# VectorE's order in a fused attention and feed-forward kernel: one LayerNorm 1 statistics step behind the output normalisation, one query padding one step earlier

### What is the reference?

```python
def attn(x):                       # x: layernorm of the input
    q, k, v = split(x @ W_qkv + b_qkv)
    a = softmax(where(fenwick_mask(T), q @ k.T * Dh ** -0.5, -inf))
    return (a @ v) @ W_proj + b_proj

def ffn(x):
    s = x @ Win + bin_                                # 64 numbers per row
    h = relu(s[..., None] * W1 + b1)                  # 64 x 16
    g = einsum('btmh,mh->btm', h, W2) + b2
    return g @ Wout + bout

x = x + attn(layernorm(x))
x = x + ffn(layernorm(x))
```

### What does the change do?

Three moves in program order; no arithmetic is added or removed.

- The LayerNorm 1 statistics of the second tile of chunk n+2 go on VectorE from step 9, behind that step's mask, to step 10, behind the output normalisation and that step's mask.
- The padding of the queries of the second tile of chunk n+1 goes on VectorE from step 0 of that chunk, behind its first mask, to the end of step 15 of chunk n.
- On ScalarE the LayerNorm 1 reciprocal deviation for chunk n+2 goes from step 10 to step 11, behind the exponential of the far scores.

```diff
@@ VectorE
-                    if s == 0:
-                        if n:
-                            pad_q(TPC * n + 1)
-                        if prev:
-                            ln2_norm(TPC * (n - 1))
+                    if s == 0 and prev:
+                        ln2_norm(TPC * (n - 1))
@@
-                    if s in (7, 9) and ahead:
-                        ln1_stats(n + 2, (7, 9).index(s))
+                    if s in (7, 10) and ahead:
+                        ln1_stats(n + 2, (7, 10).index(s))
@@
                     if s in (13, 14):
                         resid1(TPC * n, s - 13)
+                    if s == 15 and nxt:
+                        pad_q(TPC * (n + 1) + 1)
@@ ScalarE
-                    if s == 10:
+                    if s == 10 and nxt and n:
+                        v_copy(n + 1, 0)
+                    if s == 11 and nxt:
+                        far_exp(TPC * (n + 1))
                         if ahead:
                             ln1_rstd(n + 2)
-                        if nxt and n:
-                            v_copy(n + 1, 0)
-                    if s == 11 and nxt:
-                        far_exp(TPC * (n + 1))
                         if n:
                             v_copy(n + 1, 1)
```

### What did one profiled run look like?

How to read it: one execution, slowest core, us unless ns; L and a number is a source line. 1 busy time by engine, 2 the same in 40 slices (tenths; PEclk the granted TensorE clock), 3 DMA queues, 4 the chain that set the end, 5 groups by cost and what they waited for, 6 DMA issues and landing times.

```text
span 722.2 us, 17673 instructions; the slowest of 8 cores (719.9 to 722.2 us)
## 1 busy us (share of the span) xinstructions
PE 639.0 (88%) x5598; PEld 448.1 (62%) x5660; DVE 513.1 (71%) x868; ACT 378.2 (52%) x873; POOL 340.7 (47%) x477
## 2 busy tenths in 40 slices
PE   1699679999999999998999999999999999998574
PEld 0584356676767676675766676676757676675342
DVE  4310677777787878888776767776777978877764
ACT  2344335656565554656464664656564654656262
POOL 3000192524266685758581131624255785756740
PEclk9999799999999999999999999999999999999786
DMA  8999341342534243254524342342445163220321
GB/s 180 165 163 151 120 59 32 57 136 44 147 60 131 47 100 107 44 146 46 146 50 129 74 126 66 77 114 49 143 60 147 31 107 99 61 74 17 102 73 74
DMA packets 110504, 67.82 MB, mean 94 GB/s; under 512 B 97679, under 2 KB 97807, under 8 KB 110416
## 3 DMA queue, kind: packets, MB, share of 16 engines
q1 hardware_dynamic: 104688, 57.71, 33.2%
q0 software_dynamic: 5728, 8.98, 8.5%
HBM read 35.29 MB, written 16.78 MB: 72 GB/s over the span
## 4 chain that ended last, share of the span: by engine, by line
PE 55%; DVE 23%; issue 11%; ACT 7%; DMA 3%; DVEq 1%; ACTq 0%; SPq 0%
PE p_job L797 21%; PE p_job L888 10%; PE p_job L813 8%; PE p_sc L828 5%; DVE s_obuf L438 4%; DVE s_bs L382 4%; PE p_o L848 3%; ACT s_pm L635 3%; DVE s_pm L428 2%; DVE s_x L447 2%; DVE s_ebuf L420 2%; DVE s_qZ L407 2%; DMA s_xT<-s_xn 2%; DVE s_bs L450 2%; ACT s_kT L616 2%
## 5 line engine op out<-in xcount | busy, mean ns | idle before, releaser
L355 POOL TENSOR_TENSOR s_tmp<-s_vaug,s_sct 128x264 bf16<-128x264 bf16 x272 | 177.0, 685 | 194.5 <-PE p_o L879 194.5
L797 PE MATMUL p_job<-s_xT,s_wqkv 128*128 128x256 bf16 x2048 | 245.0, 275 | 8.2 <-ACT s_qT L608 4.9
L428 DVE TENSOR_TENSOR s_pm<-s_pm,s_mask 128x512 bf16<-128x512 bf16 (+1 forms) x256 | 145.8, 570 | 121.1 <-ACT s_pm L635 118.6
L797 PEld LDWEIGHTS p_job<-s_xT,s_wqkv 128*128 128x128 bf16 x2048 | 195.7, 98 | 36.0 <-issue 12.2
L635 ACT ACTIVATE s_pm<-p_sc 128x512 bf16<-128x512 f32 (+1 forms) x256 | 148.1, 581 | 68.6 <-PE p_o L848 51.3
L342 POOL TENSOR_TENSOR s_x<-s_x,s_bpb 128x256 f32<-128x256 f32 x128 | 102.6, 835 | 156.9 <-DVE s_bpb L531 78.9
L813 PE MATMUL p_job<-s_wqkv,s_xT 128*128 128x512 bf16 x483 | 114.4, 379 | 1.5
L888 PE MATMUL p_job<-s_wproj,s_oT 128*128 128x512 bf16 x465 | 110.6, 379 | 3.1 <-DVE s_pm L428 0.8
L848 PE MATMUL p_o<-s_vaug,s_pm 128*128 128x66 bf16 x992 | 73.1, 195 | 30.4 <-DVE s_obuf L438 24.7
L828 PE MATMUL p_sc<-s_qZ,s_kT 128*128 128x256 bf16 x496 | 97.8, 278 | 2.0 <-ACT s_pm L635 1.9
L608 ACT ACTIVATE s_qT<-p_job,s_col 128x256 bf16<-128x256 f32 x128 | 53.6, 471 | 79.3 <-PE p_job L797 57.3
(11 more groups left out here) (80 smaller groups left out, 500.4 us busy)
## 6 DMA issues: line engine op xcount, KB each, us to landing
s_x<-x SPq DMA_DIRECT2D x32, 512.0 KB, 4.5
y<-s_x SPq DMA_DIRECT2D x31, 512.0 KB, 3.0
s_wqkv<-wqkv POOLq DMA_DIRECT2D x3, 2048.0 KB, 35.0
s_wproj<-wproj POOLq DMA_DIRECT2D x1, 2048.0 KB, 62.9
s_xT<-s_xn SPq DMA_TRANSPOSE x59, 3.1
s_bpb<-bproj SPq DMA_DIRECT2D x1, 512.0 KB, 10.0
y<-s_x SPq DMA_DIRECT2D x2, 256.0 KB, 2.2
s_oT<-s_obuf SPq DMA_TRANSPOSE x31, 3.1
```

The lines of the kernel that those rows point to most:

```text
L355: pool.tensor_mul(tmp[:, j * VA_W + w0:j * VA_W + w0 + 4 * SLOT], vaug[:, v0 + w0:v0 + w0 + 4 * SLOT], view(sct, (t % TPC) * 48 + j * 16 + ...
L428: dve.tensor_tensor(pm[:, p0:p0 + w], pm[:, p0:p0 + w], mask[:, 0:w], OP.min).then_inc(m_mask)
L797: t = pe.matmul(b[:, k * CH:(k + 1) * CH], wqkv[:, w:w + 128], xT[:, x0:x0 + CH], start=(k == 0 and d == 0), stop=(k == 1 and d == NDC - 1))
```

### What were the times without the change?

| | before |
|---|---|
| time, median of 3 runs | 727.44 us (726.96 to 727.49) |
| the profiled execution | 723.79 us, span 722.2 us on its slowest core |
| spans of the 8 cores | 719.9 to 722.2 us |
| PE, busy | 639.0 us (88%) |
| DVE, busy | 513.1 us (71%) |
| ACT, busy | 378.2 us (52%) |
| POOL, busy | 340.7 us (47%) |
| chain that ended last | PE 55%, DVE 23%, issue 11%, ACT 7%, DMA 3% |

### What did the forecast say?

The prediction took TensorE to set the pace, standing still only where VectorE's order holds it. About 12.4 us for the statistics and 3 us for the padding, 15.4 us off 727.4 us, gave 712 us, range 704 to 721 us.

### Faster or slower?

Faster: a run takes 3.0% less time than it did.

| | before | after |
|---|---|---|
| median time | 727.47 us | 706.30 us |
| ratio, 95% interval | | 0.9701 (0.9678 to 0.9724) |
| span of the profiled execution, slowest core | 722.2 us | 704.9 us |
| fastest to slowest core of that execution | 719.9 to 722.2 us | 697.0 to 704.9 us |

The kernel became 21.2 us faster. One of the four executions of the kernel after, 806.83 us, counts in the median and not in the ratio, because the cores of one die ran at a granted clock of about 0.81 in it; the three others took 705.62 to 706.50 us. The page of the kernel after: span, busy time of the engines, and the chain that ended last.

What follows compares the result with a forecast made beforehand.

Steps and rivals of the forecast that it cites:

- the mechanism which the prediction named: Step 10: second-tile statistics on VectorE, some 1.5 us, run ahead of the output normalisation, and TensorE idles 1.33 us.
- The statistics' term: Step 10 waits for the output normalisation: 14 chunks at 1.33 us, 18.6 us, of which two thirds, about 12.4 us, counted.
- The agreement with the 24.7 us: Normalisation waits over the span, 24.7 us, less the longest, 5.0 us, leave 19.7 us, taken to agree with 18.6 us.
- The discount: Only two thirds of 18.6 us counted, since transposes already bind in three chunks and TensorE may reach the same wait sooner.
- The padding's term: Earlier query padding lets ScalarE copy the next queries without waiting: 3 us counted of TensorE's 4.9 us of waits.
- The other side: Normalised input of chunk n+2 comes 1.5 us later where transposes bind, ending at about 733 us; chance of slower 0.04.

### Why was the prediction right, and where its terms were off?

**What the change did.** The kernel went from 727.47 to 706.30 us because TensorE no longer stands still for VectorE's order; that is the mechanism which the prediction named. Before, the statistics of the second tile, some 1.5 us, ran between the last mask and the normalisation of the output, and TensorE idled until that normalisation was done. In the steady stretch from 100 to 640 us these waits fell from 13.0 us in 17 waits to 1.0 us in 5 (over all cores 12.7 to 13.5 us before, 0.9 to 2.7 us after). The waits for the copied queries, which ScalarE could make only after the padding, fell from 5.8 us in 9 to 0.4 us in 1. From the start of the output normalisation in step 2 of chunk 1 to that in step 2 of chunk 14, the same work, TensorE idled 20.0 of 526.2 us before and 3.7 of 505.9 us after, on cores where every matmul is recorded:

```profile
102.68:628.92 526.24, 506.23 (x4597) 356.54 (x4596) 408.29 (x683) 300.73 (x702) 274.89 (x387) 1.00 0.38 89
```

```profile
100.58:606.43 505.85, 502.18 (x4600) 357.95 (x4598) 416.93 (x682) 300.02 (x703) 281.71 (x387) 1.00 0.40 92
```

These are the busy times by stretch of a core before and of one after: the stretch, its length, then busy time and instructions of TensorE's matmuls, its weight loads, VectorE, ScalarE and GpSimd, then TensorE's granted clock, the busy share of the DMA engines and GB/s. The second core is through the same stretch of the program 20.4 us sooner, and 16.3 us of that is idle time of TensorE.

**The idle time is not the whole price of a wait.** The chain of waits of the kernel before shows what a job adds to it behind a wait and without one (start us, us, what):

```profile
385.53 1.91 PE p_job L797 x16
...
387.55 1.75 PE p_job L797 x16
...
406.67 0.28 PE p_o L848 x4
...
407.18 0.12 PE p_o L848 x4
```

Sixteen matmuls of one form add 1.91 us to the chain behind the wait for the queries and 1.75 us behind other work, four of another form 0.28 and 0.12 us: 0.16 us more at each restart. The ends of matmuls are modelled in these profiles, so the total has to bear this out. Between the two points above, the time in which TensorE's matmuls count as busy fell too, from 506.23 to 502.18 us for the same work. The listed waits fell from 28 to 10 there, and 18 restarts at 0.16 us are 2.9 of these 4.05 us; what the rest is no row here tells. Outside the two points, the wait for the normalisation fell in the first chunk from 3.67 to 2.28 us on one core and 2.78 us on another, and in chunk 15 from 5.0 to 3.9 us. Together with the 16.3 us of idle time and the 2.9 us of restarts that makes about 21.5 us, against 21.2 us measured. The Trainium skill, "TensorE: Matmul & The Clock Gate", sections "Single matmul latency" and "Back-to-back issue gap", gives at the full clock (398 + N) / 2.4 ns for a lone matmul of N columns and N / 2.4 + 2.5 ns from one matmul to the next, and warns that in a stream with weight loads the second can be off; by these two a restart is an estimated 163 ns, whatever N is. The trace agrees with 0.16 us at 256 and at 66 columns, and with 1.75 us for sixteen and 0.12 us for four in the stream.

Idle time from 100 to 640 us also followed the time in the other kernels. Against the 3.8 us of the kernel after it was 9.9 us higher with the statistics executed a second time ahead of the normalisation, 3.0 us with the repetition behind it, 5.4 us with 1.28 us of other work where the padding had stood and 3.1 us with the reciprocal deviation put back; the times were 9.9, 3.7, 5.3 and 2.6 us longer.

**It is the order, not the load.** The two statistics instructions executed a second time cost 9.9 us ahead of the normalisation and 3.7 us behind it, with the same work on VectorE.

**The statistics' term.** The prediction took 14 chunks at 1.33 us, 18.6 us, and left a third off, for transposes that would bind next and for places where TensorE would only arrive sooner at the same wait: 12.4 us. With the statistics moved alone the kernel took 715.18 us, 11.4 us off. The number is close, by two errors that cancel. One step of 1.33 us was taken for all, but the thirteen waits at step 10 of chunks 1 to 13 average 0.95 us (0.78 to 1.37 us), 12.3 us in all, and in chunk 0 1.4 us went; with thirteen restarts, 2.1 us, about 15.8 us were there to gain, not 18.6 us. The agreement with the 24.7 us of the whole span was by chance: 3.67 us of them lie in chunk 0 and 8.1 us in the last 80 us, where chunk 15 has no statistics to move. The discount was too large for what it stood for: of about 15.8 us, 4.4 us did not arrive, not 6.2 us. Part of these 4.4 us is in waits that grew with the statistics moved alone: those for the queries by 0.7 us and those for the transposes from at most 0.4 us to 0.9 to 2.5 us in the steady stretch. TensorE did arrive sooner at a wait, but at that for the queries, and 1.2 to 3.1 us of the waits for the normalisation were left.

**The padding's term was mis-sized.** The prediction counted 3 of TensorE's 4.9 us of waits for the queries. The padding moved alone took the kernel to 719.29 us, 7.3 us off. The waits for the queries went nearly whole, from 5.8 to 0.4 us in the steady stretch, and restarts with them. From 100 to 640 us TensorE idled 4.2 us less and waited 11 times less often (1.8 us of restarts), and the wait for the normalisation in step 2 of chunk 15 fell by 1.1 us, a wait that the prediction had set aside as lying elsewhere: 7.1 of the 7.3 us. Step 0 of VectorE is no free place: 1.28 us of other work put there cost 5.3 us, with TensorE waiting for residuals whose PSUM banks the query jobs need. Against the 3 us counted, this term is the larger part of why 712 us was forecast and 706.3 us came.

**The parts do not simply add.** 11.4 and 7.3 us are 18.7 us, both together 21.2 us. With the statistics moved alone the waits for the queries grew from 5.8 to 6.5 us, with the padding moved alone those for the normalisation from 13.0 to 14.5 us: TensorE arrived sooner at the wait that was left. The two moves remove both. Each time is known to about 2 us, so it is these waits, not the times, that show it.

**The other side.** A later normalised input of chunk n+2, which would have ended at 733 us, did not come about; the waits for the transposes rose by about 1 us in the steady stretch. The statistics fall into time in which VectorE waited for ScalarE, and in line with that its idle time before the masks fell from 118.6 to 87.0 us over the span.

### What carries over to other kernels?

Where an engine that is not the bottleneck works in program order, look for what stands directly ahead of each instruction that the bottleneck waits for, and move work with slack behind it; the gain is TensorE's idle time there and a restart for each wait, not the length of what was moved. Count such waits by stretch, one by one, before multiplying one step by the number of steps. When two waits lie on one loop, removing one can lengthen the other, as it did here by 0.7 and 1.5 us, so test them alone and together.

### What did the runs show of the hardware?

The profiled spans differ by 17.3 us and the median times by 21.2 us. The rest goes with TensorE's clock at the end of the program. The cores of the kernel after (span, mean granted clock):

```profile
core 2: 698.9 us, clock 0.974
...
core 4: 704.9 us, clock 0.964
```

From 150 to 640 us both ran at a granted clock of 1.00, which is 2.4 GHz. In the last chunk TensorE has few jobs besides the attention and waits up to 3.9 us at a time, and its clock falls; two stretches of core 2, then the same two of core 4 (columns as in the stretches above):

```profile
650.00:655.00 5.00, 5.00 (x27) 2.29 (x26) 3.08 (x6) 0.60 (x1) 3.17 (x5) 0.79 0.26 105
...
665.00:670.00 5.00, 5.00 (x38) 2.83 (x36) 2.81 (x5) 4.99 (x11) 4.59 (x8) 0.92 0.01 3
```

```profile
650.00:655.00 5.00, 3.75 (x17) 1.43 (x15) 2.78 (x4) 1.19 (x2) 4.60 (x7) 0.50 0.41 132
...
665.00:670.00 5.00, 4.00 (x31) 3.14 (x32) 2.63 (x4) 1.71 (x4) 5.00 (x9) 0.50 0.50 94
```

A stretch at 0.50 is 1.2 GHz, and core 4 has more of it: from the output normalisation in step 2 of chunk 14 to the end it needs 96.1 us, core 2 91.5 us, and core 2 of the kernel before needed 91.5 us too. The Trainium skill, "TensorE: Matmul & The Clock Gate", Part 1, says that the gate goes by how busy the engine has been lately; the trace agrees in so far as the clock falls here behind waits of several us, and in this kernel nowhere from 150 to 640 us, where TensorE hardly waits. Why one core falls further than its neighbours in the same program no run here shows. In the profiled execution of the kernel before no core was below 0.974, and its 723.79 us lie under that kernel's median of 727.47; beside the experiments the same kernel took 722.61 and 724.4 us where its slowest core showed 0.974 or 0.975, and 725.4 to 730.6 us where it showed 0.965 to 0.972. A difference of some us between two single profiles can be the clock of the last 60 us, not the change.
